# Causal mask added in VectorE's pass for the row extremes, extreme used as bias of the exponential, attention outputs copied by VectorE

## The chip, the cores and the metric

One core of a Trainium2 chip. The time is the device time of one execution in microseconds, median of the runs. The engines named here are TensorE (PE in the rows, PEld for its weight loads), VectorE (DVE), ScalarE (ACT), GpSimd (POOL) and the queue that starts most transfers (SP).

## What is computed

A small early-fusion transformer layer: 16 sequences of 36 image patches and 128 text tokens, width 256. Patches are embedded by a product, tokens by a gather. Then attention with 16 heads and a causal mask, and a feed-forward block with a gated branch ("Abel") and a mixture of 8 experts, 2 a token, whose sum is turned by the exponentials of three 256x256 matrices.

```
attn = einsum('bhql,bkl->bhqk', q_lat, c_kv) / sqrt(16)
attn = where(causal, attn, -inf)
attn = softmax(attn, axis=-1)
y    = einsum('bhqk,bkl->bhql', attn, c_kv) -> heads -> 'bqhd'
h    = h + y ;  h = h + ffn(layernorm(h))
```

The change touches only the softmax and the copy of what follows it.

## The kernel before, in words

The 16 sequences are handled as 8 pairs j (two sequences, 328 rows: 128 + 128 text, 72 patch rows). `pair_loop` runs pairs 0 and 1 by themselves, pairs 2 to 5 in a loop of two pairs a turn, and 6 and 7 by themselves. Every engine has its own in-order program; they meet only at semaphores. A pair has four rounds k, one for each group of four heads. In round n = 4j + k:

- TensorE (`round_`, line 956) forms the scores of round n in PSUM banks 0 to 3: `score(n, ..., b=0)`, then for k = 0 of pairs 2 on it waits for `s_yt` (all outputs of earlier rounds copied) and turns the normed rows of an earlier pair (`turn_xn`, lines 817 to 824), then `score(n, ..., b=1)`. `score` begins with the mask: for each of four heads a bf16 product of an identity with the mask table (line 735) and one for the patches (line 738); the scores are accumulated on top. It then works on the next pair (`before_texts`: `turn_x`, queries, `values`), and only then on the probabilities of round n-1: `turn_texts`, `turn_patches` (transposes, lines 760, 769, 771), `weigh_values` (lines 783, 790), which fills banks 4 and 5 and raises `s_pv`. `after_values` follows: Abel and gate products in k = 0, latents in k = 1, keys in k = 2.
- VectorE (`round_`, line 1702) runs in round n: for k = 0 the copy `xn_out` (line 1560), for k = 1 `text_rows` (the division by the row sums, lines 1526 and 1528); then `shift(n)`: row maxima from PSUM (1514, 1515) and the differences to `Pt` and `Pp` in SBUF (1516, 1518), raising `s_shifted`; then k = 0 `find_slots` and `ag_out`, k = 1 `patch_rows` and `add_attention`, k = 2 `k_out` (line 1506) and `both_norms` (line 1554), k = 3 `pick_experts` (lines 1569 to 1588). In the last pair sums for the matrix exponentials come in addition (`b_sum`, line 1658).
- ScalarE (`round_`, line 1285) copies the turned probabilities out (`pt_out`, `pp_out`, all copies at line 1186), then the attention outputs (`y_out`, raises `s_yt`), then runs the exponentials of round n in `probs` (lines 1222, 1223; raises `s_probs`), then further copies (`lat_out`, `k_out`).
- GpSimd norms rows, finishes rows (`finish_rows`, lines 567 to 581), sends them to the experts' regions, and for the last pairs adds to the matrix sums (lines 607, 615).

TensorE may write banks 0 to 3 again only when `s_shifted` says that round n-1 has been read. Banks 4 and 5 hold in turn the transposes, the outputs, and what `turn_xn` writes, so these wait for `s_yt`. After the eight pairs comes a tail with the last outputs, the matrix exponentials and squarings (to some 370 us), then the experts' tiles (370 to 560 us) and the final mix.

Of the kernel before, what the change touches and what calls it, by code (L numbers as in the profile page):

```python
# [13 lines left out]
BF16 = mybir.dt.bfloat16  # L14
# [63 lines left out]
def early_fusion_program(nc, ins, out):  # L78
    ctx = ExitStack()
    with ctx:  # L80
# [12 lines left out]
        identb = sb("identb", [128, 128], BF16)  # L93
        maskb = sb("maskb", [128, 2 * NQ + 2 * NPATCH], BF16)
        maskp = sb("maskp", [128, PROWS], BF16)
# [119 lines left out]
        mx = sb("mx", [128, 4, 2])  # L215
        mxp = sb("mxp", [PROWS, 4])
# [87 lines left out]
        s_shifted = sem("shifted")  # L304
# [118 lines left out]
        def _(sp):  # L423
# [22 lines left out]
            for dst, name in ((identb[:], "identb"), (maskb[:], "maskb")):  # L446
                sp.dma_start(dst, ins[name]).then_inc(s_ld_attn, 16)
            sp.wait_ge(s_ones_set, 1)
            for b in range(2):
                at = slice(NPATCH * b, NPATCH * (b + 1))  # L450
                sp.dma_start(maskp[at, at], ins["maskb"][0:NPATCH, 2 * NQ:2 * NQ + NPATCH]).then_inc(s_ld_mask, 16)
# [213 lines left out]
        def _(pe):  # L665
# [64 lines left out]
            def score(n, p, g, b):  # L730

                if b == 0:
                    after(pe, s_shifted, n)
                    for i in range(4):
                        pe.matmul(ps[:, i, 0:2 * (STEP + NPATCH)].rearrange("p (g n) -> p g n", g=2)[:, :, 0:NTXT],
                                  identb[:], maskb[:, 0:2 * NQ].rearrange("p (g n) -> p g n", g=2)[:, :, NPATCH:NQ],
                                  start=True, stop=False, skip_group_check=True)
                        pe.matmul(ps[0:PROWS, i, PP:PP + 128].rearrange("p (g n) -> p g n", g=2)[:, :, 0:NPATCH],
                                  identb[:, 0:PROWS], maskp[:].rearrange("p (g n) -> p g n", g=2),
                                  start=False, stop=False, skip_group_check=True)  # L740
                keys = kT[p][g % 2]
                for i in range(4):
                    r = slice(32 * i, 32 * i + 32)
                    pe.matmul(ps[:, i, STEP * b:STEP * b + NQ], qT[p][r, g // 2, b * SECOND:b * SECOND + NTXT],
                              keys[r, g // 2, b * NQ:(b + 1) * NQ], start=False, stop=True, skip_group_check=True)
                if b == 1:
                    for i in range(4):
# [6 lines left out]
                            start=False, stop=True, skip_group_check=True)  # L754
                    last.then_inc(s_scores, 1)

            def turn_texts(b, rp):

                for i in range(4):
# [4 lines left out]
            def turn_patches(half, rp):  # L764

                for m in range(2):
# [189 lines left out]
            def round_(j, k, par, at):  # L956
# [9 lines left out]
                if k == 0:  # L966
                    pe.wait_ge(s_q_cp, j + 1)
                    pe.wait_ge(s_k0_cp, j + 1)
                    if at == 0:
                        pe.wait_ge(s_ld_mask, 32)  # L970
# [8 lines left out]
                if not no_prev:  # L979
                    pe.wait_ge(s_probs, n)  # L980
# [10 lines left out]
                    turn_texts(0, rp)  # L991
                    turn_texts(1, rp)
                    before_patches(j, k, at)
                    turn_patches(0, rp)
                    turn_patches(1, rp)
# [16 lines left out]
            pe.wait_ge(s_ld_attn, 48)  # L1012
# [14 lines left out]
            pe.wait_ge(s_probs, n)  # L1027
            pe.wait_ge(s_xnT_cp, PAIRS - 1)
            turn_texts(0, 1)
            turn_texts(1, 1)  # L1030
            pe.wait_ge(s_l3_cp, 3)
            turn_patches(0, 1)
            turn_patches(1, 1)
# [147 lines left out]
        def _(act):  # L1181
# [38 lines left out]
            def probs(n, rp):  # L1220
                act.wait_ge(s_shifted, n + 1)
                act.activation(two(Pt[rp], 0, STEP, NQ), two(Pt[rp], 0, STEP, NQ), ACT.Exp, scale=0.25)  # L1222
                act.activation(two(Pp[rp][0:PROWS], 0, 64, NPATCH), two(Pp[rp][0:PROWS], 0, 64, NPATCH), ACT.Exp,
                               scale=0.25).then_inc(s_probs, 1)
# [42 lines left out]
            for a in range(2):  # L1267
                copy(wuq.rearrange("p (a i r n) -> p a i r n", a=2, r=2, n=HD)[:, a],
                     by_round(p_wuq)[:, a].rearrange("p r i n -> p i r n"))
# [15 lines left out]
            def round_(j, k, par, at):  # L1285
# [22 lines left out]
                if not no_prev:  # L1308
# [4 lines left out]
                    y_out(q, 0, prev_par, pg)  # L1313
                    y_out(q + 1, 1, prev_par, pg)
# [35 lines left out]
            for b in range(2):  # L1350
                y_out(q + b, b, (PAIRS - 1) % 2, 3)
# [100 lines left out]
        def _(dve):  # L1452
            step = Chain(dve, s_dve_step)
            dve.memset(maskp[:], -1e30)
# [54 lines left out]
            def shift(n, rp):  # L1509

                dve.wait_ge(s_scores, n + 1)
                st = two(ps[:, 0:4], 0, STEP, NQ)
                sp_ = two(ps[0:PROWS, 0:4], PP, 64, NPATCH)
                dve.tensor_reduce(mx[:], st, AX, ALU.max)  # L1514
                step(dve.tensor_reduce(mxp[:], sp_, mybir.AxisListType.XY, ALU.max))
                dve.tensor_tensor(two(Pt[rp], 0, STEP, NQ), st, mx[:].unsqueeze(3).to_broadcast([128, 4, 2, NQ]),  # L1516
                                  ALU.subtract)
                dve.tensor_tensor(two(Pp[rp][0:PROWS], 0, 64, NPATCH), sp_,  # L1518
                                  mxp[:].unsqueeze(2).unsqueeze(3).to_broadcast([PROWS, 4, 2, NPATCH]),
                                  ALU.subtract).then_inc(s_shifted, 1)  # L1520
# [181 lines left out]
            def round_(j, k, par, at):  # L1702
                n, a, c, e = 4 * j + k, j + 1, j - 1, j - 2
# [273 lines left out]
```

## Time and profile before

| | us |
|---|---|
| median of 3 runs (618.39 to 621.41) | 620.47 |
| the profiled execution, its own time | 622.58 |
| its span | 620.7 |
| attention, pairs 0 to 7 | about 45 to 322 |
| tail and matrix exponentials | about 322 to 370 |
| experts' tiles | about 370 to 560 |

Reading: each row of a timeline is "start, duration, engine, line, operation, output<-input, shape", rows of the same kind merged with their count; in square brackets the idle time just before and what ended it. Ends of matrix products are modelled, so the start of the next row is the better mark. Durations are from one execution under the profiler.

### The profile page before, as it was taken

The page shows a single profiled execution, that of the slowest core. Times are in us where ns is not written, and L with a number is a line of the kernel's source. Part 1 is how long each engine was busy: PE and PEld are TensorE (multiplying, and loading weights), DVE is VectorE, ACT ScalarE, POOL GpSimd, SP SyncE. Part 2 cuts the span into 40 slices and gives each one's busy share as a digit, 9 for nine tenths or more (in the row PEclk, how much of TensorE's full clock was granted, in tenths as well). Part 3 has the DMA queues.
Part 4 walks back from the last instruction along what each step waited for, and adds up shares of the span by engine and source line. Part 5 has one row for each costly group of instructions (what it writes and reads, how often), then busy time and mean ns, then how long its engine had stood idle before and what let it go on. Part 6 is the DMA issues. An engine that isn't in the chain of part 4 may idle for free.

```text
span 620.7 us, 15483 instructions
## 1 busy us (share of the span) xinstructions
PE 557.0 (90%) x4905; PEld 451.3 (73%) x4906; DVE 385.9 (62%) x1105; ACT 293.2 (47%) x724; POOL 205.6 (33%) x210
## 2 busy tenths in 40 slices
PE   6959999998989998999989999999999999996593
PEld 3646676766666666767767788999999999995472
DVE  7396778596868879595798754344333344444185
ACT  1226666464646646464551222655555555554120
POOL 6500405033425363331276450122222222222540
PEclk9978999999999999999989999999999999999697
DMA  8899999101001010100001161576777766662942
GB/s 267 226 336 350 349 349 338 58 2 44 7 9 37 0 46 1 48 2 19 29 2 47 57 246 45 162 224 213 210 211 211 206 214 224 216 206 80 280 139 99
DMA packets 67383, 90.16 MB, mean 145 GB/s; under 512 B 6001, under 2 KB 48465, under 8 KB 67217
## 3 DMA queue, kind: packets, MB, share of 16 engines
q1 hardware_dynamic: 61968, 75.54, 39.9%
q0 software_dynamic: 5376, 14.11, 6.7%
q8 instruction: 24, 0.39, 0.3%
q14 instruction: 15, 0.11, 0.1%
HBM read 51.40 MB, written 38.22 MB: 144 GB/s over the span
## 4 chain that ended last, share of the span: by engine, by line
issue 30%; PE 26%; DVE 20%; POOL 11%; ACT 8%; DMA 4%; SPq 1%; DVEq 0%; POOLq 0%
POOL eod L650 7%; PE ps L669 7%; PE ps L842 7%; ACT arena L1186 6%; DVE stats L1477 2%; POOL h_all L558 2%; PE ps L797 2%; DVE mx L1514 2%; PE ps L790 1%; PE ps L783 1%; DVE ysum L1528 1%; DMA out<-arena 1%; DMA h_all<-in_txt_w,ids 1%; DVE arena L1554 1%; DVE arena L1912 1%
## 5 line engine op out<-in xcount | busy, mean ns | idle before, releaser
L1186 ACT ACTIVATE arena<-ps 128x512 f32<-128x512 f32 (+4 forms) x313 | 137.8, 495 | 166.7 <-PE ps L760 31.6
L650 POOL DMA_INDIRECT eod<-arena,backi x48 | 46.5, 968 | 156.1 <-DVE arena L1845 155.8
L1107 PE MATMUL ps<-arena 128*128 128x128 f32 x768 | 93.7, 275 | 0.7 <-ACT arena L1186 0.7
L1116 PE MATMUL ps<-arena 128*128 x384 | 91.0, 379 | 0.0
L1107 PEld LDWEIGHTS ps<-arena 128*128 128x128 f32 x768 | 89.5, 192 | 1.0 <-ACT arena L1186 1.0
L1395 ACT ACTIVATE arena<-ps,eb1T 128x128 f32<-128x128 f32 x192 | 54.9, 369 | 64.8 <-PE ps L1107 64.7
L1845 DVE SCALAR_TENSOR_TENSOR arena<-ps,share,eb2w 128x256 f32<-128x256 f32 x48 | 23.2, 484 | 85.9 <-PE ps L1116 59.5
L1116 PEld LDWEIGHTS ps<-arena 128*128 128x128 f32 x384 | 69.1, 190 | 8.0
L592 POOL DMA_INDIRECT xg<-xrow,slots x48 | 47.1, 982 | 72.3 <-DVE slots L1600 59.7
L669 PE MATMUL ps<-arena 128*72 128x256 f32 (+5 forms) x240 | 62.2, 404 | 0.4 <-DMA arena<-in_uq_pad 0.4
L842 PE MATMUL ps<-arena 128*128 128x256 f32 x256 | 61.3, 389 | 0.6 <-DVE pre_all L1566 0.6
L842 PEld LDWEIGHTS ps<-arena 128*128 128x128 f32 x256 | 48.1, 195 | 7.6 <-DVE pre_all L1566 0.8
L1514 DVE TENSOR_REDUCE mx<-ps 128x8 f32<-128x1312 f32 x32 | 48.6, 1517 | 5.6 <-PE ps L750 5.6
L669 PEld LDWEIGHTS ps<-arena 128*128 128x128 f32 (+1 forms) x240 | 38.4, 169 | 16.9 <-issue 3.6
L1516 DVE TENSOR_TENSOR arena<-ps,mx 128x1312 f32<-128x1312 f32 x32 | 48.8, 1525 | 1.1
L576 POOL TENSOR_TENSOR xrow<-arena,gam 128x768 f32<-128x768 f32 x8 | 13.8, 1723 | 97.8 <-DVE arena L1554 97.8
L1222 ACT ACTIVATE arena<-arena 128x1312 f32<-128x1312 f32 x32 | 41.5, 1298 | 9.6 <-DVE arena L1518 9.6
L783 PE MATMUL ps<-arena 128*32 128x128 f32 x512 | 33.4, 280 | 7.3 <-ACT arena L1186 6.9
L760 PE MATMUL ps<-ident,arena 128*128 128x128 f32 x256 | 33.8, 275 | 2.0 <-ACT arena L1186 0.9
L760 PEld LDWEIGHTS ps<-ident,arena 128*128 128x128 f32 x256 | 28.6, 141 | 7.7 <-issue 5.3
L783 PEld LDWEIGHTS ps<-arena 128*32 128x32 f32 x512 | 16.2, 109 | 19.9 <-ACT arena L1186 15.9
L1404 ACT ACTIVATE eb2w<-arena,share 128x256 f32 x48 | 24.7, 515 | 11.1 <-issue 11.0
(202 smaller groups left out, 927.9 us busy)
## 6 DMA issues: line engine op xcount, KB each, us to landing
arena<-in_ew SPq DMA_DIRECT2D x56, 512.0 KB, 3.7
xg<-blank SPq DMA_DIRECT2D x21, 1088.0 KB, 13.3
arena<-xg SPq DMA_DIRECT2D x48, 136.0 KB, 2.9
arena<-eod SPq DMA_DIRECT2D x8, 512.0 KB
out<-arena SPq DMA_DIRECT2D x16, 128.0 KB
arena<-in_patches SPq DMA_DIRECT2D x3, 432.0 KB, 9.4
arena<-eod SPq DMA_DIRECT2D x8, 144.0 KB
arena<-in_eb SPq DMA_DIRECT2D x1, 1024.0 KB, 9.9
```

The costliest lines, as they stand in the source:

```text
L592: pool.indirect_dma_start(out=xg, out_offset=bass.IndirectOffsetOnAxis(ap=slots[p][0:n, 3 * k + u:3 * k + u + 1], axis=0), in_=xrow[p][0:n ...
L650: pool.indirect_dma_start(out=eod, out_offset=bass.IndirectOffsetOnAxis(ap=backi[:, t:t + 1], axis=0), in_=eo[t % 2], in_offset=None).then ...
L669: last = pe.matmul(o, a, b, start=(n == 0), stop=(n == len(pairs) - 1))
L760: last = pe.transpose(ps[:, 4 + b, i * NTXT:(i + 1) * NTXT], Pt[rp][:, i, b * (STEP + NPATCH):b * (STEP + NPATCH) + NTXT], ident[:])
L783: pe.matmul(ps[32 * i:32 * i + 32, 4 + b, text:text + NTXT], Vt[p][:, b, VW * h:VW * h + 32], PTt[b][:, i, :], start=True, stop=False, ski ...
L842: last = pe.matmul(ps[:, bank, m * D:(m + 1) * D], lhsT[:, k, m * 128:(m + 1) * 128], rhs[:, k, :], start=(start and k == 0), stop=(k == 1 ...
L1107: last = pe.matmul(ps[:, 1 + p, m * 128:(m + 1) * 128], w1[p][:, k, m * 128:(m + 1) * 128], tokT[p][:, k, :], start=(k == 0), stop=(k == 1))
L1116: last = pe.matmul(ps[:, 4 + p, 0:D], hidT[p][:, k, :], w, start=(k == 0), stop=(k == 3))
L1186: return act.activation(o, i_, ACT.Copy)
L1395: last = act.activation(hidT[p][:, m, :], ps[:, 1 + p, m * 128:(m + 1) * 128], ACT.Gelu, bias=eb1T[:, bass.ds(4 * e + m, 1)])
L1514: dve.tensor_reduce(mx[:], st, AX, ALU.max)
L1516: dve.tensor_tensor(two(Pt[rp], 0, STEP, NQ), st, mx[:].unsqueeze(3).to_broadcast([128, 4, 2, NQ]), ALU.subtract)
```

## The change

The eight mask products a round leave TensorE. The mask is now added by VectorE in a fused instruction (`tensor_tensor_reduce`) that reads scores from PSUM and the mask from SBUF, writes the sum and gives the row's extreme. The queries' weights are scaled by -0.25 at the start, so that scores come negated and the extreme is a minimum; the exponential then takes the sum with scale -1 and the extreme as its bias, one instruction for each head and sequence. The difference pass of VectorE is gone. `s_masked` is raised three times a round (first text, second text, patches) and `s_probs` too, and TensorE waits for them one after the other. The copy of the attention outputs moves from ScalarE to VectorE, behind the mask pass (in round 3 of pairs 2 on behind `pick_experts`, which moves ahead of it). One table load falls away (`identb`), and two small sign changes of the mask tables come ahead of the first pass.

```diff
 def score(n, p, g, b):
     if b == 0:
-        after(pe, s_shifted, n)
-        for i in range(4):
-            pe.matmul(ps[:, i, ...], identb[:], maskb[...], start=True, stop=False, ...)
-            pe.matmul(ps[0:PROWS, i, PP:PP + 128]..., identb[:, 0:PROWS], maskp[...], start=False, ...)
+        after(pe, s_masked, 3 * n)
...
-def turn_texts(b, rp):
+def turn_texts(b, rp, n):
+    pe.wait_ge(s_probs, 3 * n - 2 + b)
...
-def turn_patches(half, rp):
+def turn_patches(half, rp, n):
+    if half == 0:
+        pe.wait_ge(s_probs, 3 * n)
...
 def probs(n, rp):
-    act.wait_ge(s_shifted, n + 1)
-    act.activation(two(Pt[rp], 0, STEP, NQ), two(Pt[rp], 0, STEP, NQ), ACT.Exp, scale=0.25)
-    act.activation(two(Pp[rp][0:PROWS], 0, 64, NPATCH), ..., ACT.Exp, scale=0.25).then_inc(s_probs, 1)
+    for b in range(2):
+        act.wait_ge(s_masked, 3 * n + b + 1)
+        for i in range(4):
+            r = Pt[rp][:, i, STEP * b:STEP * b + NQ]
+            last = act.activation(r, r, ACT.Exp, scale=-1.0, bias=low[rp][:, b, i:i + 1])
+        last.then_inc(s_probs, 1)
+    act.wait_ge(s_masked, 3 * n + 3)
+    for i in range(4):
+        r = Pp[rp][0:PROWS, i, :].rearrange("p (g n) -> p g n", g=2)[:, :, 0:NPATCH]
+        last = act.activation(r, r, ACT.Exp, scale=-1.0, bias=lowp[rp][:, i:i + 1])
+    last.then_inc(s_probs, 1)
...
-def y_out(q, b, p, g):                      # ScalarE
-    act.wait_ge(s_pv, q + 1)
-    copy(yTs[p][:, g, b * NQ:(b + 1) * NQ], ps[:, 4 + b, 0:NQ]).then_inc(s_yt, 1)
...
-def shift(n, rp):
+def mask(n, rp):
     dve.wait_ge(s_scores, n + 1)
-    dve.tensor_reduce(mx[:], st, AX, ALU.max)
-    step(dve.tensor_reduce(mxp[:], sp_, mybir.AxisListType.XY, ALU.max))
-    dve.tensor_tensor(two(Pt[rp], 0, STEP, NQ), st, mx[:]..., ALU.subtract)
-    dve.tensor_tensor(two(Pp[rp][0:PROWS], 0, 64, NPATCH), sp_, mxp[:]..., ALU.subtract).then_inc(s_shifted, 1)
+    dve.memset(carry[:, 0:1], 0.0)
+    for b in range(2):
+        hidden = maskt[:, NPATCH:NPATCH + NQ] if b == 0 else maskt[:, 0:NQ]
+        for i in range(4):
+            at = slice(STEP * b, STEP * b + NQ)
+            last = dve.tensor_tensor_reduce(Pt[rp][:, i, at], ps[:, i, at], hidden, 1.0, 3e38, ALU.add, ALU.min,
+                                            low[rp][:, b, i:i + 1])
+        last.then_inc(s_masked, 1)
+    for i in range(4):
+        last = dve.tensor_tensor_reduce(Pp[rp][0:PROWS, i, :]..., ps[0:PROWS, i, PP:PP + 128]...,
+                                        maskp[:]..., 1.0, 3e38, ALU.add, ALU.min, lowp[rp][:, i:i + 1])
+    last.then_inc(s_masked, 1)
+
+def y_out(q, p, g):                         # VectorE
+    for b in range(2):
+        dve.wait_ge(s_pv, q + 1 + b)
+        dve.tensor_copy(yTs[p][:, g, b * NQ:(b + 1) * NQ], ps[:, 4 + b, 0:NQ]).then_inc(s_yt, 1)
...
 def round_(j, k, par, at):                  # VectorE
-    shift(n, k % 2)
+    mask(n, k % 2)
+    if k == 3 and at > 1:
+        pick_experts(e, par)
+    if k or at:
+        y_out(q, of, g)
     if k == 0 and at > 1:
         dve.wait_ge(s_ag_mm, e + 1)
         find_slots(j - 3, 1 - par, 7, BESIDE)
...
-    if k == 3:
-        if at > 1:
-            pick_experts(e, par)
```

## Rows read from the trace of the kernel before

**Rows 1.** Page, part 1: busy us (share of span) xinstructions of each engine.

```profile
PE 557.0 (90%) x4905; PEld 451.3 (73%) x4906; DVE 385.9 (62%) x1105; ACT 293.2 (47%) x724; POOL 205.6 (33%) x210
```

**Rows 2.** Table of stretches: length, busy us of PE, PEld, DVE, ACT, POOL; clock.

```profile
177.00:212.00 35.00, 31.88 (x385) 23.20 (x383) 27.90 (x70) 19.80 (x44) 15.24 (x14) 1.00 0.06 20
```

**Rows 3.** Chain that ended last, around the start of pair 4: start, us, what.

```profile
174.55 0.31 issue
...
174.97 0.85 DVE arena L1560
...
175.95 0.64 PE ps L760 x4
```

**Rows 4.** Timeline of VectorE, from round 1 of pair 4 to pair 5.

```profile
192.27 0.25 DVE L1526 RECIPROCAL rec<-ps 72x16 f32<-72x16 f32 x1 [1.63 <-PE ps L797]
...
203.44 1.52 DVE L1514 TENSOR_REDUCE mx<-ps 128x8 f32<-128x1312 f32 x1
...
207.16 0.16 DVE L1572 COPY logit<-pre_all 128x24 f32 x1
...
210.12 0.17 DVE L1588 TENSOR_TENSOR counts<-counts 128x8 f32<-128x8 f32 x1
210.21 0.83 DVE L1560 COPY arena<-ps 128x656 f32<-128x656 f32 x1
210.96 1.52 DVE L1514 TENSOR_REDUCE mx<-ps 128x8 f32<-128x1312 f32 x1
```

**Rows 5.** Timeline of TensorE over the same end of a pair.

```profile
207.38 0.51 PE L790 MATMUL ps<-arena 36*32 36x164 f32 x16
...
211.19 1.06 PE L760 MATMUL ps<-ident,arena 128*128 128x128 f32 x8
```

**Rows 6.** Timeline of TensorE, start of pair 2: mask, scores, `turn_xn`, transposes.

```profile
101.78 0.28 PE L735 MATMUL ps<-maskb,identb 128*128 128x256 bf16 x1
...
102.45 0.56 PE L744 MATMUL ps<-arena 32*128 32x164 f32 x8
102.94 0.79 PE L822 MATMUL ps<-ident,xrow 72*128 72x72 f32 x6
...
104.90 0.49 PE L760 MATMUL ps<-ident,arena 128*128 128x128 f32 x3
```

**Rows 7.** Timeline of VectorE: the two fused multiply-and-sum instructions of the kernel.

```profile
396.14 0.41 DVE L1866 CUSTOM_DVE_ANT_0 ysum<-ps,gcw 128x256 f32<-128x256 f32 x1
396.48 0.08 DVE L1866 DVE_READ_ACCUMULATOR2_ANT zmo<- 128x1 f32 x1
396.60 0.42 DVE L1866 CUSTOM_DVE_ANT_0 ysum<-ps,gcw 128x256 f32<-128x256 f32 x1
```

**Rows 8.** Timeline of VectorE: a small instruction that accompanies another.

```profile
278.85 0.08 DVE L1579 MATCH_VALUE_LOAD where<-best,logit 128x8 f32 x1
```

**Rows 9.** Timeline of the tail: the last `pick_experts`, GpSimd's additions, `turn_xn`.

```profile
322.86 3.77 POOL L615 TENSOR_TENSOR arena<-arena 128x512 f32<-128x512 f32 x3
...
323.43 0.73 PE L822 MATMUL ps<-ident,xrow 72*128 72x72 f32 x6
...
326.90 0.17 DVE L1588 TENSOR_TENSOR counts<-counts 128x8 f32<-128x8 f32 x1
```

**Rows 10.** Timeline of ScalarE: four Gelus with a bias from SBUF.

```profile
397.64 1.15 ACT L1395 ACTIVATE arena<-ps,eb1T 128x128 f32<-128x128 f32 x4 [1.51 <-PE ps L1107]
```

**Rows 11.** Page, part 5: the exponential; busy us, mean ns, idle before.

```profile
L1222 ACT ACTIVATE arena<-arena 128x1312 f32<-128x1312 f32 x32 | 41.5, 1298 | 9.6 <-DVE arena L1518 9.6
```

**Rows 12.** Timelines of TensorE and VectorE at the start of pair 7.

```profile
278.93 0.79 PE L822 MATMUL ps<-ident,xrow 72*128 72x72 f32 x6
...
280.27 3.72 PE L842 MATMUL ps<-arena 128*128 128x256 f32 x16
...
280.31 0.17 DVE L1588 TENSOR_TENSOR counts<-counts 128x8 f32<-128x8 f32 x1
```

**Rows 13.** Timeline of TensorE: the values product in round 3 of pair 1.

```profile
96.56 1.13 PE L723 MATMUL ps<-arena 128*128 128x256 f32 x4 [0.86 <-ACT arena L1209]
```

More of the change, by code:

```diff
@@ L214, in early_fusion_program @@
         carry = sb("carry", [128, 2])
-        mx = sb("mx", [128, 4, 2])
-        mxp = sb("mxp", [PROWS, 4])
+        low = [sb(f"low{k}", [128, 2, 4]) for k in range(2)]
+        lowp = [sb(f"lowp{k}", [PROWS, 4]) for k in range(2)]
         rec = sb("rec", [128, 3, HEADS])
@@ L445, in _ @@
             load_patches(2)
-            for dst, name in ((identb[:], "identb"), (maskb[:], "maskb")):
-                sp.dma_start(dst, ins[name]).then_inc(s_ld_attn, 16)
+            sp.dma_start(maskb[:], ins["maskb"]).then_inc(s_ld_mask, 16)
             sp.wait_ge(s_ones_set, 1)
@@ L744, in score @@
                     pe.matmul(ps[:, i, STEP * b:STEP * b + NQ], qT[p][r, g // 2, b * SECOND:b * SECOND + NTXT],
-                              keys[r, g // 2, b * NQ:(b + 1) * NQ], start=False, stop=True, skip_group_check=True)
+                              keys[r, g // 2, b * NQ:(b + 1) * NQ], start=True, stop=True, skip_group_check=True)
                 if b == 1:
@@ L753, in score @@
                             keys[r, g // 2, patches_of].rearrange("p (g n) -> p g n", g=2),
-                            start=False, stop=True, skip_group_check=True)
+                            start=True, stop=True, skip_group_check=True)
                     last.then_inc(s_scores, 1)
-            def turn_texts(b, rp):
+            def turn_texts(b, rp, n):
+                pe.wait_ge(s_probs, 3 * n - 2 + b)
                 for i in range(4):
@@ L1267, in _ @@
             for a in range(2):
-                copy(wuq.rearrange("p (a i r n) -> p a i r n", a=2, r=2, n=HD)[:, a],
-                     by_round(p_wuq)[:, a].rearrange("p r i n -> p i r n"))
+                act.activation(wuq.rearrange("p (a i r n) -> p a i r n", a=2, r=2, n=HD)[:, a],
+                               by_round(p_wuq)[:, a].rearrange("p r i n -> p i r n"), ACT.Copy, scale=-0.25)
             copy(identp[:, 0:NPATCH], ident[0:PROWS, NPATCH:PROWS])
@@ L1349, in _ @@
             shares(PAIRS - 3, 1)
-            for b in range(2):
-                y_out(q + b, b, (PAIRS - 1) % 2, 3)
             c = PAIRS - 1
@@ L1453, in _ @@
             step = Chain(dve, s_dve_step)
-            dve.memset(maskp[:], -1e30)
+            dve.memset(maskb2[:], -1e30)
+            dve.memset(maskt[:], 0.0)
             dve.memset(mv1[:], 1.0)
@@ L1710, in round_ @@
                     text_rows(c, 6)
-                shift(n, k % 2)
+                if at == 0 and k == 0:
+                    dve.wait_ge(s_ld_mask, 48)
+                    dve.tensor_scalar(maskt[:, NPATCH:NQ], maskb[:, NPATCH:NQ], -1.0, None, ALU.mult)
+                    step(dve.tensor_scalar(maskp[:], maskb2[:], -1.0, None, ALU.mult))
+                mask(n, k % 2)
[3 more added lines that the diff above has]
+                    y_out(q, of, g)
                 if k == 0 and at > 1:
@@ L1770, in _ @@
             c = PAIRS - 1
+            y_out(8 * PAIRS - 2, 1, 3)
             dve.wait_ge(s_ag_mm, c)
```

55 lines of the change are left out of this document (20 added, 35 removed).

## The prediction

> **What bounds the kernel now.** I read the page's busy line first [rows 1]: TensorE is busy for 557.0 us of 620.7, VectorE for 385.9 and ScalarE for 293.2. That invites the reading that TensorE sets the pace everywhere. The table of stretches narrows it: in one pair of the attention loop (35 us) TensorE is busy 31.88 us, VectorE 27.90, ScalarE 19.80 [rows 2]. So nobody is full there, and the order of the waits decides. The chain of waits gives the answer [rows 3]: at the end of a pair it runs through VectorE's copy at line 1560 and only then into TensorE's transposes at line 760. VectorE's timeline [rows 4] shows where that strand begins: from the reciprocal of round 1 (192.27) to the copy of the next round 0 (210.21) VectorE works without a gap, 17.94 us. TensorE meanwhile finished the previous group's values at 207.38 + 0.51 = 207.89 [rows 5], more than 2 us earlier. From line 1560's end the chain is TensorE's (transposes, values, Abel), then VectorE's `ag_out` and `text_rows`, then TensorE's until the patch reciprocal. So a pair is about half VectorE's strand and half TensorE's, and the mask products on TensorE mostly lie beside the first half.
>
> **Part 1, the mask products leave TensorE.** One round's eight begin at 101.78, and the scores follow at 102.45 [rows 6]: 0.67 us, 32 times, 21.4 us in all. Only where TensorE ends the chain is this a gain. In pairs 2 to 6 it isn't: round 0's scores follow the strand of VectorE, round 1's scores are followed by the wait for `ag_out`, rounds 2 and 3 run beside the strand. It counts in pairs 0 and 1.
>
> **Part 2, the mask pass on VectorE.** Before, `shift` takes 207.16 - 203.44 = 3.72 us of VectorE's queue [rows 4]. After, it is 8 fused instructions of 164 columns and 4 of 72. The kernel has two of this kind, of 256 columns from PSUM: the custom instruction starts at 396.14, its accumulator read 0.34 later, the next one 0.12 after that [rows 7]. Taking off 92 columns at 1.04 ns each (line 1560's 656 columns hold the queue for 0.75 us [rows 4], of which that is 0.68) leaves 0.34 - 0.096 = 0.244 us for 164 columns and 0.148 for 72. The read costs 0.12 with a semaphore wait behind it, which the new code lacks. A read that overlaps wholly would cost 0; the nearest row of a similar small companion is the match-value load, 0.08 long [rows 8], and as neighbours overlap a little I take 0.07. So the pass is 8 x 0.314 + 4 x 0.218 + 0.03 for the memset = 3.4 us, between 2.6 (reads free) and 4.0 (reads at 0.12). Against 3.72 that is -0.3 a round, between -1.1 and +0.3.
>
> The Trainium skill ("VectorE: DVE Perf Modes", section "The TRN2 errata — SBUF-src ops pay a fixed extra latency per instruction") speaks against this edit: a fixed latency is paid between instructions, so many small tiles pay it many times. By its row for PSUM sources, 120 cycles plus the columns, the twelve would take 3.2 us without their reads (an estimate from that page), so 3.9 with mine; the sum would be 4 us higher.
>
> **Part 3, the outputs copied by VectorE.** Two copies of 164 columns a round. Line 1560's 656 columns hold the queue for 0.75 us and last 0.83 [rows 4], so 164 columns hold it 0.24 and last 0.33: 0.48 us in the queue, 0.49 until the second has landed behind a running instruction. In rounds 0 and 1 they fall into idle time of VectorE (it waits for Abel, and for the patch transposes), and cost nothing. In round 2 they stand in front of `k_out` and `both_norms`: +0.48 on the strand. Queued behind each wait for `s_pv` is all of VectorE's later work, but the values are done before the mask pass ends in round 2 and before `pick_experts` ends in round 3, so the wait itself is short.
>
> Round 3 is the costly one. `y_out` comes after `pick_experts`, and TensorE's round 0 waits for `s_yt` before `turn_xn`. Before, ScalarE copied the outputs at once and `turn_xn` ran beside `pick_experts`. After, the order is: pick ends, two copies (0.49), wake-up 0.03, `turn_xn`, second scores, `turn_x` (102.94 to 104.90 = 1.96 [rows 6]), transposes. That is 2.48 us from the end of pick. Before, the transposes started at 211.19 [rows 5] and pick ended at 210.12 + 0.17 = 210.29 [rows 4]: 0.90. The difference is +1.58 us a pair.
>
> **Sum for a pair of the loop:** 0.48 + 1.58 - 2 x 0.3 = +1.4 us (two mask passes lie on the strand; the other two are covered by waits). With the bounds of the pass, -0.1 to +2.7. Four such transitions (pairs 2 to 6) give +5.7, less 0.5 at the one where the chain already stands 0.31 us and a little more at the loop's branch between pick and the copy at 174.97 [rows 3]. Into the last pair `turn_xn` is followed by 3.72 us of squarings, so TensorE alone decides. There it starts at 278.93 and pick ends at 280.31 + 0.17 = 280.48 [rows 12]; it moves to 280.48 + 0.52, 2.07 later, and with round 2's 0.48 and two passes that is +1.9. Together +7.1, with bounds -1 and +13.
>
> **The tail.** In round 3 of the last pair VectorE's pick ends only at 326.90 + 0.17 = 327.07, held up while GpSimd runs line 615's three additions until 322.86 + 3.77 = 326.63 [rows 9]. It covers nothing today: `turn_xn` runs at 323.43 [rows 9]. After the change it waits for pick and the copies, 327.07 + 0.52 = 327.6: +4.1 us, straight on the chain. The mask pass doesn't enter, since GpSimd sets that end. Between +3 and +5.
>
> **Part 4, ScalarE.** It loses two copies a round (about 0.5 us) and has 12 exponentials where it had two; those took 1.30 us [rows 11] and some 0.35 for the patches. No trace row has an exponential of one group with a pointer as bias. The nearest, four Gelus of 128 columns with such a bias, take 1.15 us [rows 10], 0.26 apart. A column costs at most 1 ns (1312 of them in 1298 ns [rows 11]), so I take 0.30 for 164 columns and 0.20 for 72: 3.2 us a round. In the loop this is hidden, ScalarE has 15 us free. In pairs 0 and 1 it isn't: the values of round 3 wait for ScalarE's `k_out` behind the exponentials (0.86 us at 96.56 [rows 13]), and there TensorE's 0.67 a round is partly given back. Following the rounds through, pairs 0 and 1 gain 1.5 us, between a gain of 4 (exponentials start early, while VectorE masks the rest) and a loss of 1.
>
> The Trainium skill ("ScalarE: Activation LUTs", section "What ACT_TABLE_LOAD costs") gives 280 ns plus 0.833 ns a column for an activation with a pointer bias and an overlap of 93 ns; an estimate by that is 3.6 us a round, and the gain of the first pairs would fall from 1.5 to about 0.6. The Gelus, 0.26 us apart, are a little below its 0.29.
>
> The loads (one of 32 KB fewer) and the two sign changes before the first pass (0.4 us) cancel within 0.4 us and are left out.
>
> **The sum:** -1.5 + 7.1 + 4.1 = +9.7 us. The profiled execution took 622.58 us (span 620.7) and the median is 620.47; 2.1 us of scatter that isn't in the difference. So 620.5 + 9.7 = 630 us.
>
> **The rivals.** (a) TensorE is the bound after all, as its busy line suggests, and the mask products come off the end in every round, except the first: 31 x 0.67 = 20.8, so 600 us. It would need VectorE's strand from the patch reciprocal to `turn_xn` to be shorter than TensorE's own way. TensorE has 207.89 - 192.27 - 2 x 0.67 + 0.5 (the first scores) = 14.8 us there; VectorE after the change has 210.29 - 192.27 + 1.0 - 0.6 = 18.4. With two passes on the strand, it decides from a mask pass under 1.6 us. Against it stand [rows 3] and [rows 5]. Partly true, where TensorE ends the chain in some rounds that I count to VectorE, it gives 610 to 617. Together 12%.
> (b) The fused pass at its lower bound of 2.6 us: -1.6 x 5 = -8, so 622 us, no change that can be told. 14%.
> (c) Each fused instruction waits for its accumulator read to the end: 0.42 - 0.096 + 0.08 = 0.40 us for 164 columns, 0.31 for 72, a pass of 4.5 us; +1.1 x 10 on the strand, 641 us. 10%.
> (d) The forecast, 624 to 637 us: 64%. All the edit's removals are certain from the diff, so that it doesn't do what it says is no case of weight.
>
> **Range and chances.** About 0.5% (3.1 us) is what a measurement of this kernel can tell from no change. 8 in 10 need (d), (b) and some of (c): 619 to 638. Slower by more than 0.5%: (d) whole, (c), and a little of (b), 0.75; within: 0.13; faster: 0.12.
>
> **What would show it.** On VectorE: custom instructions and reads, a pass of about 3.4 us from first to last. Round 2: the two copies directly behind the pass and no idle time until pick's end. Round 0 of pairs 2 to 7: `turn_xn` starting about 0.05 us behind the second copy, with TensorE standing some 3 us in front of it and naming VectorE's copy as releaser; before, it stood nowhere for that. The period of a pair about 36.8 us against 35.2 to 35.9. Tail: `turn_xn` 4 us later relative to the last pair's patch reciprocal. Wrong it would be if the pass takes 2.6 us or less, if TensorE's wait before `turn_xn` is below 1 us, or if the values of round 3 still wait for ScalarE in the loop, which would mean that the exponentials and not the picks end last.

## The result and the profile after

The changed kernel takes 635.06 us (median of 4 runs, 631.47 to 640.05); the kernel before took 620.69 beside it. Ratio 1.0244, 95% interval 1.0202 to 1.0286: slower by 14.4 us, where 9.7 was forecast with a range of 619 to 638. The profiled execution is the longest of the four (640.05 us, span 638.1), so differences taken from it sum to some 3 us more than the medians do.

Page of the changed kernel: parts 1, 3 and 5 (busy us, mean ns, idle before).

```profile
PE 551.6 (86%) x4649; PEld 444.8 (70%) x4650; DVE 372.4 (58%) x1844; ACT 341.7 (54%) x980; POOL 205.0 (32%) x210
...
q14 instruction: 24, 0.20, 0.1%
...
L1217 ACT ACTIVATE arena<-arena,low 128x164 f32<-128x164 f32 x256 | 85.9, 435 | 0.9 <-DVE low L1509 0.7
...
L1509 DVE CUSTOM_DVE_ANT_0 arena<-ps,maskt 128x164 f32<-128x164 f32 x256 | 66.1, 323 | 3.9 <-issue 3.8
...
L1523 DVE COPY arena<-ps 128x164 f32<-128x164 f32 x64 | 17.9, 321 | 31.8 <-PE ps L786 31.8
L1222 ACT ACTIVATE arena<-arena,lowp 72x72 f32<-72x72 f32 x128 | 34.7, 349 | 0.0
```

Against [rows 1] TensorE and VectorE both have less work (551.6 for 557.0, 372.4 for 385.9) and the kernel is slower: the amount of work on these two did not cost it. Only ScalarE has more, 341.7 for 293.2: the exponentials took 41.5 us and the patches' share before [rows 11], and take 85.9 + 34.7 now.

Waits of TensorE from 95 to 325 us in the changed kernel: who released it, total us, times, longest.

```profile
PE ps L723 <- ACT arena L1201: 10.9, 6, 2.0
PE ps L818 <- DVE arena L1523: 8.8, 6, 2.1
```

The first is the values' product waiting for ScalarE's keys; it was 5.2 us before:

```profile
PE ps L723 <- ACT arena L1209: 5.2, 6, 0.9
```

The second is `turn_xn` (line 818 now) waiting for the copies on VectorE; before there was none. Timeline of VectorE at the end of pair 2: the last rounds' mask passes, pick, the copies.

```profile
123.92 0.33 DVE L1509 CUSTOM_DVE_ANT_0 arena<-ps,maskt 128x164 f32<-128x164 f32 x1
124.17 0.08 DVE L1509 DVE_READ_ACCUMULATOR2_ANT low<- 128x1 f32 x1
124.17 0.32 DVE L1509 CUSTOM_DVE_ANT_0 arena<-ps,maskt 128x164 f32<-128x164 f32 x1
...
126.52 0.56 DVE L1523 COPY arena<-ps 128x164 f32<-128x164 f32 x2
...
133.16 0.17 DVE L1575 COPY logit<-pre_all 128x24 f32 x1
133.37 0.83 DVE L1576 TENSOR_TENSOR counts<-counts 128x8 f32<-128x8 f32 x1
...
134.45 0.79 DVE L1580 TENSOR_TENSOR gap<-best 128x3 f32<-128x3 f32 x1
...
136.78 0.17 DVE L1591 TENSOR_TENSOR counts<-counts 128x8 f32<-128x8 f32 x1 [0.18 <-DVE counts L1590]
136.91 0.56 DVE L1523 COPY arena<-ps 128x164 f32<-128x164 f32 x2
138.92 0.84 DVE L1563 COPY arena<-ps 128x656 f32<-128x656 f32 x1 [1.45 <-PE ps L818]
```

The fused instructions follow each other every 0.25 us, and the accumulator's read lies wholly beside the next one. A pass lasts from 123.92 to 126.52, 2.6 us, where `shift` took 3.72 [rows 4]. But `pick_experts`, called pick from here on, lasts 133.16 to 136.95, 3.8 us for 3.1 [rows 4], and the copies stand behind it. TensorE over the same time:

```profile
134.83 0.56 PE L737 MATMUL ps<-arena 32*128 32x164 f32 x8
137.53 1.35 PE L818 MATMUL ps<-ident,xrow 72*128 72x72 f32 x6 [2.14 <-DVE arena L1523]
...
141.06 1.92 PE L754 MATMUL ps<-ident,arena 128*128 128x128 f32 x8
```

`turn_xn` starts 0.06 us behind the copies' end (136.91 + 0.56), as forecast. What was not forecast is its length, 1.35 us where it took 0.79 [rows 6], and that of the eight transposes, 1.92 where they took 1.06 [rows 5]. Table of stretches of 1 us (length, busy of PE, PEld, DVE, ACT, POOL, granted clock, DMA share, GB/s):

```profile
135.00:136.00 1.00, 0.39 (x8) 0.14 (x8) 0.93 (x10) 1.00 (x4) 0.95 (x3) 1.00 0.06 16
136.00:137.00 1.00, 0.00 (x0) 0.00 (x0) 0.75 (x6) 1.00 (x5) 0.00 (x0) 0.69 0.00 0
137.00:138.00 1.00, 0.47 (x3) 0.47 (x4) 0.48 (x2) 0.81 (x5) 0.00 (x0) 0.50 0.02 8
...
143.00:144.00 1.00, 1.00 (x16) 0.88 (x18) 0.00 (x0) 0.98 (x3) 0.00 (x0) 0.90 0.00 0
144.00:145.00 1.00, 0.93 (x27) 0.46 (x24) 0.00 (x0) 1.00 (x5) 0.00 (x0) 1.00 0.00 0
```

Within the stand of 2.14 us (to 137.53) the granted clock falls from 1.00 to 0.50, from 2.4 to 1.2 GHz, and comes back only behind 143. From pair 2 on there are six such falls, of 3 to 10 us. Five come with a stand before `turn_xn` (the tail's among them), one behind the values' stand of 1.94 us at 207.06; four like stands of the values, 1.68 to 1.97 us, and the two shortest before `turn_xn`, 0.25 and 0.90, have none. Summing over all stretches of 1 us from 40 to 345 (to 360 in e2 and e3, whose tails lie later) what the clock lacks of 1.00, doubled, gives the time at 1.2 GHz: 13.5 us in the kernel before, 47.8 in the changed one.

At the start of pair 4, where the loop branches back, VectorE:

```profile
175.18 0.56 DVE L1523 COPY arena<-ps 128x164 f32<-128x164 f32 x2
178.27 0.84 DVE L1563 COPY arena<-ps 128x656 f32<-128x656 f32 x1 [2.52 <-issue]
```

It waits for nothing that the profile shows, for 2.52 us; in the kernel before VectorE stood 0.40 us there, and the chain 0.31 [rows 3]. VectorE has 1844 instructions instead of 1105, and the instruction queue carries 24 packets instead of 15. And the tail:

```profile
336.10 1.19 DVE L1591 TENSOR_TENSOR counts<-counts 128x8 f32<-128x8 f32 x1
337.21 0.55 DVE L1523 COPY arena<-ps 128x164 f32<-128x164 f32 x2
...
337.81 1.36 PE L818 MATMUL ps<-ident,xrow 72*128 72x72 f32 x6 [6.35 <-DVE arena L1523]
```

`turn_xn` stands 6.35 us for the last pick, which ends only after GpSimd's additions, and runs at half clock: its row lasts 1.36 us for 0.73 [rows 9]. The starts of the reciprocal of the text rows, one a pair, give the periods and place the loss. Number 0 falls in pair 1; so the period from 1 to 2 takes in the start of pair 3, the one from 2 to 3 the start of pair 4 and the loop's branch, and the one from 6 to 7 the tail:

| period, us | before | after | difference |
|---|---|---|---|
| to the first one | 80.25 | 79.80 | -0.45 |
| 0 to 1 | 34.70 | 33.93 | -0.8 |
| 1 to 2, 2 to 3, 3 to 4, 4 to 5 | 35.18, 35.71, 35.23, 35.18 | 38.04, 39.14, 35.99, 36.90 | +2.9, +3.4, +0.8, +1.7 |
| 5 to 6 | 37.33 | 41.06 | +3.7 |
| 6 to 7 | 39.94 | 45.08 | +5.1 |
| to the end of the span | 287.2 | 288.2 | +1.0 |

### The profile page after: what moved, and what is told of

Read it like the earlier page. It is cut to its first block, busy times and chain, and to the rows that moved or that the text cites. A ratio compares the mean times of both kernels' runs of the same rounds, so it can differ in the third digit from the quotient of the medians.

```text
span 638.1 us, 16061 instructions
## 1 busy us (share of the span) xinstructions
PE 551.6 (86%) x4649; PEld 444.8 (70%) x4650; DVE 372.4 (58%) x1844; ACT 341.7 (54%) x980; POOL 205.0 (32%) x210
## 4 chain that ended last, share of the span: by engine, by line
PE 28%; issue 27%; DVE 22%; POOL 10%; ACT 7%; DMA 3%; SPq 0%; DVEq 0%; POOLq 0%; ACTq 0%
PE ps L669 8%; POOL eod L650 7%; PE ps L838 6%; ACT arena L1178 5%; DVE arena L1509 3%; DVE arena L1557 2%; POOL h_all L558 2%; DVE stats L1469 2%; PE ps L793 2%; ACT arena L1217 2%; PE ps L779 2%; PE ps L754 1%; PE ps L786 1%; PE ps L818 1%; DVE ysum L1531 1%
## 5 line engine op out<-in xcount | busy, mean ns | idle before, releaser
L1178 ACT ACTIVATE arena<-ps 128x512 f32<-128x512 f32 (+3 forms) x249 | 123.2, 544 | 147.5 <-PE ps L846 30.9
L1217 ACT ACTIVATE arena<-arena,low 128x164 f32<-128x164 f32 x256 | 85.9, 435 | 0.9 <-DVE low L1509 0.7
L1855 DVE SCALAR_TENSOR_TENSOR arena<-ps,share,eb2w 128x256 f32<-128x256 f32 x48 | 23.2, 484 | 86.9 <-PE ps L1108 60.5
L1509 DVE CUSTOM_DVE_ANT_0 arena<-ps,maskt 128x164 f32<-128x164 f32 x256 | 66.1, 323 | 3.9 <-issue 3.8
L754 PE MATMUL ps<-ident,arena 128*128 128x128 f32 x256 | 38.8, 300 | 3.6 <-ACT arena L1217 2.0
L754 PEld LDWEIGHTS ps<-ident,arena 128*128 128x128 f32 x256 | 32.7, 155 | 9.8 <-issue 5.9
L1523 DVE COPY arena<-ps 128x164 f32<-128x164 f32 x64 | 17.9, 321 | 31.8 <-PE ps L786 31.8
L1222 ACT ACTIVATE arena<-arena,lowp 72x72 f32<-72x72 f32 x128 | 34.7, 349 | 0.0
L765 PE MATMUL ps<-ident,arena 128*128 128x128 f32 x128 | 30.1, 306 | 2.9 <-DVE ysum L1531 2.1
```

The source lines that it names most:

```text
L754: last = pe.transpose(ps[:, 4 + b, i * NTXT:(i + 1) * NTXT], Pt[rp][:, i, b * (STEP + NPATCH):b * (STEP + NPATCH) + NTXT], ident[:])
L1178: return act.activation(o, i_, ACT.Copy)
L1217: last = act.activation(r, r, ACT.Exp, scale=-1.0, bias=low[rp][:, b, i:i + 1])
L1509: last = dve.tensor_tensor_reduce(Pt[rp][:, i, at], ps[:, i, at], hidden, 1.0, 3e38, ALU.add, ALU.min, low[rp][:, b, i:i + 1])
```

## The experiments

Times are medians; the kernel before ran beside each (619 to 621 us), and the ratios are taken to that. "At 1.2 GHz" is the sum described above, from the one profiled execution of each.

| | us | ratio to before, 95% interval | at 1.2 GHz, us |
|---|---|---|---|
| the change | 635.1 | 1.0244 (1.0202, 1.0286) | 47.8 |
| e1, copies ahead of pick | 624.7 | 1.0106 (1.0061, 1.0152) | 20.5 |
| e2, copies alone | 647.7 | 1.0471 (1.0410, 1.0532) | 47.7 |
| e3, mask alone | 654.0 | 1.0565 (1.0526, 1.0604) | 58.0 |
| e4, TensorE kept busy | 634.2 | 1.0269 (1.0211, 1.0326) | 13.2 |
| e5, the same, shorter | 633.2 | 1.0195 (1.0139, 1.0251) | 27.3 |
| e6, e1 and keys earlier | 620.7 | 1.0020 (0.9994, 1.0046) | 23.2 |
| e7, round 3 on ScalarE, keys earlier | 617.8 | 0.9957 (0.9935, 0.9979) | 23.9 |
| e8, e7 with a straight loop | 612.0 | 0.9869 (0.9840, 0.9898) | 13.7 |
| e9, the change, straight loop | 632.9 | 1.0190 (1.0151, 1.0229) | 41.0 |
| e10, before, straight loop | 618.9 | 0.9978 (0.9947, 1.0008) | 6.8 |
| e11, before, exponentials split | 655.9 | 1.0565 (1.0523, 1.0607) | 30.7 |
| e12, before, straight loop, keys earlier | 616.8 | 0.9963 (0.9949, 0.9977) | 13.2 |

**e1. The copies in front of pick.** Only the place in VectorE's queue is altered.

```diff
 def round_(j, k, par, at):                  # VectorE
     mask(n, k % 2)
-    if k == 3 and at > 1:
-        pick_experts(e, par)
     if k or at:
         y_out(q, of, g)
+    if k == 3 and at > 1:
+        pick_experts(e, par)
```

> The changed kernel with VectorE's two output copies ahead of pick_experts in round 3 (as in the other rounds) instead of behind it. Theory A (TensorE stands still before turn_xn because the copies are queued behind pick, and its clock falls to 1.2 GHz after that stand): the wait before turn_xn goes (2.1 us in the changed kernel, 6.4 in the tail), but pick now starts only when the values are done, some 1.7 us after the mask pass, so the copy xn_out and with it the transposes come late and TensorE stands about 2 us there instead. Loop: no gain beyond 0.5 us a pair. Tail: gains up to 6 us, since GpSimd's additions no longer hold turn_xn. 624 to 632 us, and the clock tells which. Rival B (only the number of VectorE's instructions matters, not their order): same as the changed kernel, 635 us.

Measured 624.7, 10.3 us less than the change; with each kernel taken against the one before that ran beside it (619.1 here), 8.8 us less. TensorE's wait for the copies is down to 0.9 us, and the time at 1.2 GHz from 47.8 to 20.5, so both go into this gain. The copies now wait for the values on VectorE, ahead of pick: from the patch rows' reciprocal to pick's start it takes 15.3 to 16.9 us where the change takes 13.0 to 13.4. Waits of TensorE in e1, 95 to 325 us:

```profile
PE ps L723 <- ACT arena L1201: 10.7, 6, 2.0
...
PE ps L754 <- DVE arena L1563: 6.4, 3, 3.9
```

The wait for ScalarE's keys is as large as in the changed kernel, and a new one, for the copy of line 1563 behind pick (longest at the loop's branch), has taken part of the gain.

**e2. The copies alone**, on the kernel before: `y_out` moved to VectorE, pick ahead of it, mask products and `shift` as before.

> The kernel before with only the output copies moved to VectorE, at the places of the change (behind pick in round 3); mask products, difference pass and the two exponentials stay. Theory A: the copies alone cost 0.5 + 1.6 us a pair and 4 in the tail, and the stand of TensorE before turn_xn (about 3 us, as the pass is longer) takes its clock down as well: 634 to 646 us, with stretches of clock 0.50 behind each turn_xn. Rival B (the split exponentials and the fused pass are what costs): 621 to 624 us.

```profile
PE ps L822 <- DVE arena L1518: 11.4, 5, 2.5
PE ps L723 <- ACT arena L1209: 5.2, 6, 0.9
```

647.7 us, above the range expected and worse than the whole change. In the waits of TensorE the stand before `turn_xn` is there, the one for the keys is not: 5.2 us as in the kernel before. So these two waits have separate causes, the first the copies, the second the mask part.

**e3. The mask alone**: the changed kernel with `y_out` back on ScalarE ahead of the exponentials.

> The changed kernel with the output copies back on ScalarE, ahead of its exponentials as before: mask, fused pass and split exponentials alone. Theory A: no stand before turn_xn, no fall of the clock there; VectorE's strand is 2 x 1.15 us shorter a pair, but ScalarE's exponentials (3.65 us a round against 1.65) start after the copies, so that the values of round 3 wait some 3 us for its k_out: 616 to 626 us. Rival B (the fused pass with split exponentials costs by itself): 633 us or more.

```profile
PE ps L723 <- ACT arena L1201: 18.8, 6, 3.1
PE ps L765 <- ACT arena L1178: 6.2, 5, 1.5
PE ps L718 <- ACT arena L1178: 6.1, 6, 1.1
```

654.0 us, the opposite of what I expected. TensorE's three largest waits, all new or grown, name ScalarE. Against the kernel beside them (619.1) the two parts cost 29 and 35 us alone, and 14 together. The waits suggest why: taking the copies from ScalarE gives room to its exponentials, and the shorter mask pass gives room to VectorE's copies.

**e11. Only the exponentials split**, on the kernel before, to settle e3: mask products, `shift` and copies stay, the two large exponentials become twelve.

```diff
-act.activation(two(Pt[rp], 0, STEP, NQ), two(Pt[rp], 0, STEP, NQ), ACT.Exp, scale=0.25)
-act.activation(two(Pp[rp][0:PROWS], 0, 64, NPATCH), ..., ACT.Exp, scale=0.25).then_inc(s_probs, 1)
+for b in range(2):
+    for i in range(4):
+        r = Pt[rp][:, i, STEP * b:STEP * b + NQ]
+        act.activation(r, r, ACT.Exp, scale=0.25, bias=zero[:])
+for i in range(4):
+    ...
+    last = act.activation(r, r, ACT.Exp, scale=0.25, bias=zero[0:PROWS])
+last.then_inc(s_probs, 1)
```

> Kernel before, with only the exponentials altered: twelve a round (eight of the text rows, four of the patch rows) with a bias of zeros, where the kernel before has two large ones. Masks by TensorE, the shift by VectorE and the copies on ScalarE stay as before. The twelve took 3.65 us a round in the changed kernel. Theory (with the copies left on ScalarE, its chain of exponentials, copies, values and keys sets the pace, and that is what made the mask alone cost 654.0 us): 645 to 658 us, with ScalarE named before TensorE's transposes of the values and keys and before its products. Rival (the mask pass on VectorE is what cost it): at most 625 us, as ScalarE has 20 us of work in 35 us.

655.9 us, 35 more than the kernel before, as in e3: splitting the exponentials costs the whole of it as long as the copies stay on ScalarE, and the mask pass adds nothing to it that can be told. Timelines of ScalarE and of TensorE in round 2 of a pair of e11:

```profile
182.93 0.51 ACT L1187 ACTIVATE arena<-ps 128x164 f32<-128x164 f32 x2 [0.94 <-PE ps L791]
...
183.68 2.67 ACT L1226 ACTIVATE arena<-arena,zero 128x164 f32<-128x164 f32 x8
186.25 1.07 ACT L1229 ACTIVATE arena<-arena,zero 72x72 f32<-72x72 f32 x4
187.24 0.93 ACT L1210 ACTIVATE arena<-ps,arena 128x328 f32<-128x328 f32 x2
```

```profile
188.22 1.60 PE L724 MATMUL ps<-arena 128*128 128x256 f32 x4 [2.56 <-ACT arena L1210]
```

ScalarE works without a gap from the attention outputs' copy to the keys at 188.17, and TensorE stands 2.56 us for them. ScalarE is busy for only 55% of the span; it still sets the pace in e11, because exponentials, copies and keys stand in one queue in series with TensorE's work.

**e4 and e5. TensorE kept busy in front of `turn_xn`**, to part the stand from the clock: in the changed kernel 24 (e5: 16) transposes of the identity into an unused bank stand ahead of the wait for `s_yt`, 52 (46) in the tail.

```diff
 if k == 0 and at > 1:
+    for i in range(24):
+        pe.transpose(ps[:, 6, (i % 4) * 128:(i % 4 + 1) * 128], ident[:], ident[:])
     pe.wait_ge(s_yt, q)
     turn_xn(e, par, 4)
```

> The changed kernel, and TensorE does 24 transposes of the identity into a free bank ahead of each wait before turn_xn in the pairs, 52 in the tail (2.6 and 5.7 us at full clock); nothing of the result depends on them. Theory A: the granted clock stays at 1.00 behind turn_xn, though every wait lasts as long; 619 to 625 us. Rival (the clock's fall is harmless because VectorE and the waits set the pace): 633 to 637 us, with the clock at 1.00.

> As the busy-TensorE kernel, but with 16 transposes in the pairs and 46 in the tail: there 24 of them ended some 0.5 us after the copies and so delayed turn_xn themselves (1.8 us at pair 2, where the wait is only 0.25 us). Theory A: with the filling ending ahead of the copies, what remains against the changed kernel is the clock alone. The loop pairs measure 36 us where the clock stays up against 38 to 39 where it falls; so 628 to 631 us, against 635. If the clock didn't matter: 634 to 637.

Measured 634.2 and 633.2: no gain, or 2 us, and not the gain that was expected. The clock did what the edit wanted (13.2 us at 1.2 GHz in e4, the level of the kernel before), and TensorE's rows behind the wait have their old length. TensorE in e4 at the start of pair 3, and VectorE's copies:

```profile
136.63 2.84 PE L970 MATMUL ps<-ident 128*128 128x128 f32 x24
139.31 0.73 PE L818 MATMUL ps<-ident,xrow 72*128 72x72 f32 x6
...
141.22 1.04 PE L754 MATMUL ps<-ident,arena 128*128 128x128 f32 x8
```

```profile
138.21 0.56 DVE L1527 COPY arena<-ps 128x164 f32<-128x164 f32 x2
```

But the added transposes end behind the copies and delay `turn_xn` themselves: by 0.5 us here, by 2.1 at pair 6, by 2.3 at pair 2, where the change has next to no stand. Four places in each pair part the two effects: the patch rows' reciprocal, pick's start and end, the start of `turn_xn`, and the next text rows' reciprocal. Summed over the six periods from number 1 to number 7, in us:

| | before | the change | e4 |
|---|---|---|---|
| text rows' reciprocal to the patch rows' | 39.8 | 39.8 | 39.8 |
| patch rows' reciprocal to pick's start | 92.0 | 82.1 | 81.7 |
| pick | 23.5 | 27.0 | 27.0 |
| pick's end to the start of `turn_xn` | -10.2 | 3.4 | 8.9 |
| start of `turn_xn` to the next text rows' reciprocal | 73.5 | 83.9 | 72.9 |

In the last row e4 does the same work as the change in 11.0 us less, and that is the clock, but for something under 1 us of the stand at the loop's branch. The row above it shows what the filling costs, 5.5 us, and 2.3 more at pair 2. Of the whole way from the first to the last reciprocal 3.6 us less are left (266.5 for 270.1, and 253.3 before). The same account gives some 10 us for e5. These are single executions, the change's the longest of its four and e4's the shortest. By the medians, with the same delays added back, the clock is worth 6 to 9 us. So it is about half of the loss, and more in the profiled execution; e4 and e5 hide it in their times because the filling delays the engine. No run holds the clock without delaying the engine, so the size stays an estimate.

**e6. Keys earlier.** e1 with ScalarE's `k_out` of round 2 between the text rows' exponentials and the patches'.

```diff
         last.then_inc(s_probs, 1)
+    before_patches()                        # k = 2: k_out(a, 1 - par, 0, 6)
     act.wait_ge(s_masked, 3 * n + 3)
```

> The copies-first kernel, and in round 2 ScalarE makes the next pair's first key copy (k_out) ahead of the four patch exponentials instead of behind them. Theory: in round 3 TensorE's values wait 1.7 to 2.0 us for that copy, and with copies first the values' end decides when VectorE may start pick; 1.0 us a pair from pair 0 on, so 617 to 620 us. Rival (the values' wait is covered by VectorE): 624 to 625 us, as before this edit.

620.7, another 4 us back, and level with the kernel before. The wait at line 723 falls from 10.7 to 4.1 us. In e1 this wait counts, because the copies, and pick behind them, wait for the values: from the patch rows' reciprocal to pick's start it is now 14.3 to 14.6 us instead of 15.3 to 16.9. Keys earlier in the change as it was made was not run.

**e7. Round 3's copies back on ScalarE**, between its two groups of text exponentials; copies of rounds 0 to 2 stay on VectorE, keys early.

```diff
         last.then_inc(s_probs, 1)
+        if b == 0:
+            between()                       # k = 3: both y_out of round 3
...
-    if k or at:                             # VectorE
+    if (k or at) and k != 3:
         y_out(q, of, g)
```

> The changed kernel, with round 3's two output copies back on ScalarE, between its first four text exponentials and the other four, and with the earlier key copy; rounds 0 to 2 as in the change. Theory: neither pick nor turn_xn waits any more; turn_xn starts at once behind the first scores, no stand there, and VectorE's strand is two short passes (2.57 instead of 3.72 us) less what pick loses to GpSimd. 34.5 us a pair and no 6 us wait in the tail: 608 to 616 us. Rival (ScalarE is the bound once it copies again): 625 us or more.

617.8 us, faster than before by 0.4%, and slower than expected. Up to number 5 the periods are 33.2 to 34.2 us where the kernel before has 34.7 to 35.7, but the one that takes in the start of pair 4 is 40.9. VectorE there:

```profile
174.46 0.84 DVE L1569 COPY arena<-ps 128x656 f32<-128x656 f32 x1 [2.87 <-issue]
```

**e8, e9, e10. The loop written out straight on VectorE**, in e7, in the changed kernel and in the kernel before.

```diff
-pair_loop(dve, pair)
+for j in range(PAIRS):
+    pair(j, j % 2, j if j < 2 or j > PAIRS - 3 else MIDDLE)
```

> Changed kernel with the keys' transpose ahead of the patch exponentials, round 3's attention copies on ScalarE (as in the kernel with round 3 on ScalarE, 617.8 us), and VectorE's loop over the pairs written out straight, so that its queue has no branch back. The kernel with the loop has one period of 40.9 us between the reciprocals where the others take 34 to 35.6: at the start of pair 4 VectorE stands 2.87 us before the normalization of the query, and TensorE's clock is at 1.2 GHz for 10 us behind it. Theory (the branch back costs the stand, the stand costs the clock): the stand goes, that period becomes 34 to 36 us, the time 611 to 614 us. Rival (the stand is the fetch of new instructions, whatever the form of the loop; straight code needs more of it): stands of some 2 us stay, or there are more of them, and the time is 616 to 622 us.

> Changed kernel, nothing else altered, with VectorE's loop over the pairs written out straight. In the changed kernel VectorE stands 2.52 us at the start of pair 4 (0.40 us in the kernel before). Theory: of the loss of 14.4 us some 2.5 to 4 us are this branch back, so 631 to 633 us. Rival: that time is hidden beside the wait for the attention copies, and the time is 635 us as in the changed kernel.

> Kernel before, nothing else altered, with VectorE's loop over the pairs written out straight: the control of the two runs beside it. VectorE stands 0.40 us at its branch back. Theory: no change, 619 to 621 us. Rival: if straight code by itself were worth several us, 614 to 617 us here too, and the gain of the other two would not be due to what the change added to the loop's body.

e8 takes 612.0 us, 5.8 less than e7, and its periods in the loop are 33.7 to 33.8. In e7 some 10 us at 1.2 GHz follow the stand at the branch, in e8 none. In e9 the stand is gone as well (VectorE, start of pair 4):

```profile
176.30 0.84 DVE L1563 COPY arena<-ps 128x656 f32<-128x656 f32 x1 [0.96 <-PE ps L818]
```

but its time falls by 2.2 us only, with intervals that overlap. VectorE waits here 0.96 us for `turn_xn` in any case, so at most 1.6 of the 2.52 us were the branch's own. e10 gains 0.2%, not told from nothing. So the branch costs what hangs on VectorE at that moment. Waits of TensorE in e8 from 95 to 325 us, the two that this was about, and TensorE at the start of pair 4 (`turn_xn` without a stand, transposes at full clock):

```profile
PE ps L723 <- ACT arena L1201: 3.5, 5, 0.7
...
PE ps L818 <- ACT arena L1178: 1.7, 5, 0.4
```

```profile
167.21 0.78 PE L818 MATMUL ps<-ident,xrow 72*128 72x72 f32 x6
170.19 1.09 PE L754 MATMUL ps<-ident,arena 128*128 128x128 f32 x8 [0.85 <-DVE arena L1569]
```

**e12. The control of e8**: the kernel before with both side edits, straight loop and early keys, and nothing of the change.

> Kernel before with VectorE's loop over the pairs written out straight and the keys' copy (k_out, first half) put ahead of the patch exponential in round 2: the same two side edits as in the best kernel so far (612.0 us), but none of the change. With the straight loop alone the kernel before takes 618.9 us, and TensorE waits 5.2 us in it for the keys' copy of ScalarE (6 times, longest 0.9). Theory (the mask pass and the copies on VectorE carry the gain of the 612.0 us kernel, 34.0 us a pair against 35.2): the early keys give at most these 5 us back and more likely 0 to 2, since the patch exponential is then late for TensorE's transposes of round 2, so 616 to 620 us. Rival (the gain is that of the side edits): 611 to 614 us.

616.8 us, ratio 0.9963. So of e8's 1.3% the side edits carry 0.4, and the change's own parts, with round 3's copies left on ScalarE, 0.9, some 6 us.

## Why the prediction was off, step by step

The time fell into the range, and slower was forecast. That owes something to luck: two terms of the sum were wrong by more than its whole miss, with opposite signs, and one of them was a mechanism that the prediction left out.

**What bounds the kernel: right.** The order of the waits decides, not TensorE's busy share; 5.4 us less of it came with 14 us more. Rival (a) fell.

**The mask pass: mis-sized.** 3.4 us forecast, 2.6 measured, the condition under which rival (b) gave 622 us, and the first of the three signs listed as speaking against the forecast. The columns' estimate of 0.244 us held (0.25); the reads, put at 0.07 each, cost nothing. The Trainium skill ("VectorE: DVE Perf Modes", section "The TRN2 errata — SBUF-src ops pay a fixed extra latency per instruction") led to 3.9 us (3.2 and twelve reads at 0.07 make 4.0); the trace, with its 2.6, doesn't agree here. With round 2's copies the way to pick's start became 9.9 us shorter in the six periods, where the forecast's terms for it come to some 0.6.

**The copies behind pick: right in place and size.** The stand before `turn_xn` names VectorE's copy, 8.8 us in the six waits up to 325 us, 0.25 to 2.14 each, where some 3 were forecast for each. In two of them it is below 1 us, the second sign listed. The terms behind pick gave 1.58 x 4 - 0.5 + 2.1 + 4.1 = 12 us. Measured at full clock, with the way from `turn_xn` to the transposes taken from e4 where the change's clock is low, they come to 12 as well.

**Pick: taken as fixed.** It was put at 3.1 us and took 3.6 to 3.8 (8.5 for 7.9 in the last pair), 3.5 us more in the six periods. Two of its small operations last 0.83 and 0.79 us, and they end within 0.02 us of the ends of GpSimd's rows of line 577 and 578 (134.18 and 135.22). In the kernel before only one of them was held so long, as pick began later; in e1, where pick begins behind most of GpSimd's rows, they last 0.22 and 0.16 and pick 2.3 to 2.5 us:

```profile
207.36 0.78 DVE L1573 TENSOR_TENSOR counts<-counts 128x8 f32<-128x8 f32 x1
```

```profile
134.95 0.22 DVE L1576 TENSOR_TENSOR counts<-counts 128x8 f32<-128x8 f32 x1
```

**The clock: the step that failed.** The prediction let TensorE stand 3 us a pair and gave that no price beyond the stand. Five of the seven stands before `turn_xn`, all of 1.68 us or more, came with 3 to 10 us at 1.2 GHz, and the products behind them are what the next pair waits for. By e4's table that is some 10 to 11 us in the profiled execution, 6 to 9 by the medians, the largest term that the sum lacked. The change's own profile shows it without e4: in the period from 3 to 4 the clock is full behind a stand of 0.90, and from `turn_xn` to the reciprocal it takes 12.0 us; in the one from 1 to 2, with the fall at 136, it takes 14.2. With 9.3 us less up to pick's start, 3.5 more in pick, 10 to 11 for the clock and about 1 for the branch, the 11.2 us forecast for these six periods become 16 to 17; 17.6 were measured.

**ScalarE: mis-sized, and right for a wrong reason.** "In the loop this is hidden, ScalarE has 15 us free" took a sum for a place. The exponentials lie in front of `k_out`, and TensorE's values behind it: 10.9 us of waiting instead of 5.2, the third sign listed. In the change as made this wait was covered all the same. Pick stands behind the mask pass and does not wait for the values: its start lies 13.0 to 13.4 us behind the patch rows' reciprocal in the change, and 13.0 to 13.2 in e7 and e8, where the wait for the keys is 4.7 and 3.5 us. It costs time as soon as something of VectorE's waits for the values or ScalarE has the copies too: e6 against e1 (4 us), e3 and e11 (35 us). Twelve exponentials take 3.65 us a round, not 3.2: eight in 2.67 and four in 1.07 us, less an overlap. The Trainium skill ("ScalarE: Activation LUTs", section "What ACT_TABLE_LOAD costs") gave 3.6, and the trace agrees: 435 ns for 164 columns where its figures give 417.

**The branch back: wrong sign.** 0.5 us was taken off there; VectorE stood 2.52. It is worth some 2 us or less in the changed kernel (e9, not clear of the noise), and 6 where nothing covers it (e8 against e7).

**By place.** First pairs -1.2 (forecast -1.5), four loop transitions +8.8 (5.2), into the last pair +3.7 (1.9), tail +5.1 (4.1). Rival (c) fell, since the reads overlap.

## What to carry to other kernels

Where an edit makes TensorE stand, price the products behind the stand at the lower clock too: here the clock cost 6 to 11 us, beside 12 for the order itself. So a copy that TensorE waits for goes in front of small work and not behind it. An engine with free time in the table of stretches isn't free at every place: before work is added to it, write down what stands behind that work in its queue and which product waits for that. Whether such a wait costs anything depends on the order: the wait for the keys was covered in the change and cost 4 us once the copies came first. The change as made loses 2.4%, and its parts in other places, round 3's copies left on ScalarE, win 0.9% over a control with the same side edits.

## What was not expected of the hardware

- Fused instructions of 164 columns from PSUM follow one another every 0.25 us, with the accumulator read fully beside the next. In [rows 7] the next one started 0.12 behind its read.
- A stand of TensorE of 2.14 us went with about 7 us at 1.2 GHz, while others of 1.7 to 2.0 us had 3 us of it, 7, or none. In e8, which waits for no semaphore longer than 1.6 us from 95 to 325, one fall is left in that time, 3.4 us long.
- At the loop's branch VectorE stood 2.52 and 2.87 us with its larger loop body, 0.40 before; a straight loop removed it in e9. That it is the fetch of instructions is suggested by the instruction queue's packets (24 for 15), not shown: e8 has 22 and no such stand.
- Two small VectorE operations of 8 and 3 columns lasted 0.83 and 0.79 us and ended with GpSimd's running row, while in e1 they took 0.22 and 0.16.
